# Last attention: the value products of two key tiles issued together

**Trace summary.** The page is one execution under the profiler, slowest core; times in us unless marked ns, Lnnn a source line. Parts: engine busy times, 40 slices in busy tenths (PEclk is TensorE's granted clock), DMA queues, the critical chain, the costliest instruction groups (busy, mean ns, idle before and its releaser), DMA issues.

```text
span 3276.7 us, 55606 instructions
## 1 busy us (share of the span) xinstructions
PE 2912.6 (89%) x20718; PEld 1616.3 (49%) x20844; DVE 2401.1 (73%) x5167; ACT 1792.0 (55%) x4719; POOL 1267.5 (39%) x1195
## 2 busy tenths in 40 slices
PE   4997899998797799999796799998499999999998
PEld 3993466666442466666443466665133333333332
DVE  8323898986586888987486766663788888888883
ACT  3112577776422577776322566663066767667776
POOL 0001898897101898988100111111223232323221
PEclk9658999999998899999898799999599999999999
DMA  5411111111000111111000111100334243433320
GB/s 144 109 29 71 24 24 36 33 26 36 19 0 20 23 25 35 24 36 35 19 0 23 52 39 39 36 20 23 107 94 120 77 124 83 115 93 110 99 80 15
DMA packets 166445, 173.61 MB, mean 53 GB/s; under 512 B 22620, under 2 KB 153990, under 8 KB 161670
## 3 DMA queue, kind: packets, MB, share of 16 engines
q1 hardware_dynamic: 159774, 166.86, 19.1%
q10 hardware_dynamic: 6400, 3.18, 0.4%
HBM read 85.34 MB, written 55.31 MB: 43 GB/s over the span
## 4 chain that ended last, share of the span: by engine, by line
PE 76%; DVE 11%; ACT 6%; issue 3%; DMA 1%; POOL 1%; SPq 0%; POOLq 0%; ACTq 0%; DVEq 0%
PE ps L486 7%; PE ps L1463 7%; PE ps L104 7%; PE ps L1438 6%; PE ps L1453 6%; PE ps L520 4%; PE ps L506 3%; PE ps L538 3%; PE ps L263 3%; PE ps L498 3%; PE ps L477 3%; PE ps L748 3%; PE ps L754 3%; PE ps L760 3%; DVE h_mx L1643 2%
## 5 line engine op out<-in xcount | busy, mean ns | idle before, releaser
L1643 DVE TENSOR_REDUCE h_mx<-ps 128x1 f32<-128x512 f32 x1024 | 646.2, 682 | 70.1 <-PE ps L1438 69.9
L1568 ACT ACTIVATE h_pt<-ps 128x512 f32<-128x512 f32 x1024 | 549.2, 601 | 221.2 <-PE ps L1453 219.7
L560 ACT ACTIVATE l_pm<-ps,l_nmx 128x128 f32<-128x128 f32 x1024 | 360.6, 378 | 206.3 <-DVE l_nmx L633 206.2
L1438 PE MATMUL ps<-h_ks,h_qs 96*128 96x512 bf16 x1024 | 398.0, 391 | 37.9 <-DMA h_ks<-in_ones 24.2
L1453 PE MATMUL ps<-h_qs,h_ks 96*128 96x512 bf16 x1024 | 387.4, 383 | 2.9 <-ACT h_pt L1568 2.6
L465 POOL TENSOR_TENSOR l_t<-l_t 128x1024 f32<-128x1024 f32 x128 | 302.4, 2362 | 52.7 <-DVE l_t L624 52.7
L486 PE MATMUL ps<-l_wq,R 128*128 128x512 f32 x512 | 261.7, 636 | 64.2 <-DVE l_t L624 44.1
L429 POOL TENSOR_TENSOR l_pm<-l_pm,l_rc 128x1024 f32<-128x1024 f32 x128 | 242.9, 1898 | 133.9 <-DVE l_rc L649 132.4
L1463 PE MATMUL ps<-h_pt,h_va 128*32 128x512 f32 x2048 | 273.2, 606 | 0.0
L458 POOL TENSOR_TENSOR l_t<-l_t,l_inv 128x1024 f32<-128x1024 f32 x128 | 243.6, 1903 | 0.0
L1453 PEld LDWEIGHTS ps<-h_qs,h_ks 96*128 96x128 bf16 x1024 | 98.7, 98 | 279.6 <-ACT h_pt L1568 171.3
(11 more groups left out here) (213 smaller groups left out, 6121.8 us busy)
## 6 DMA issues: line engine op xcount, KB each, us to landing
qk_scratch<-h_part SPq DMA_DIRECT2D x96, 384.0 KB, 3.6
h_qs<-qk_scratch SPq DMA_DIRECT2D x16, 1152.0 KB
h_ks<-qk_scratch SPq DMA_DIRECT2D x16, 1152.0 KB
c_w<-in_taps SPq DMA_DIRECT2D x32, 512.0 KB, 5.3
l_vs<-l_vt SPq DMA_DIRECT2D x32, 512.0 KB, 5.7
l_vs<-l_vt SPq DMA_DIRECT2D x32, 384.0 KB, 3.7
a_xin<-in_x SPq DMA_DIRECT2D x16, 256.0 KB, 5.6
s_scratch<-m_s SPq DMA_DIRECT2D x16, 256.0 KB, 2.0
```

The lines of the kernel that those rows point to most:

```text
L560: ins = a.e.activation(self.PM[:, k, w8, :], ps[:, 4 + half, 128 * (w8 % 4):128 * (w8 % 4) + 128], ACT.Exp, bias=self.nmx[:, k, w8:w8 + 1] ...
L1438: pe.e.matmul(ps[:, at % 3, :], QS[0:KR, k, h, 128 * qt:128 * qt + 128], KS[0:KR, k, h, :], start=True, stop=True).then_inc(self.seen, 1)
L1568: a.e.activation(self.PT[:, key % 2, j, n, :], ps[:, 3 + at % 3, :], ACT.Exp, scale=1.0 / math.sqrt(8.0)).then_inc(self.exp, 1)
L1643: v.e.tensor_reduce(mx[:, b % 2, u:u + 1], ps[:, at % 3, :], AX, ALU.max, negate=True).then_inc(self.maxed, 1)
```

**Timings so far.**

| | before |
|---|---|
| median of 3 runs | 3276.99 us (3274.91 to 3284.14) |
| the profiled execution: its own time | 3278.54 us |
| its span in the trace | 3276.7 us |
| mean granted TensorE clock | 0.936 |
| busy over the span: PE, DVE, ACT, POOL | 2912.6, 2401.1, 1792.0, 1267.5 us |
| busy from 2500 to 2700 us: PE, DVE, ACT, POOL | 194.36, 174.35, 139.78, 66.00 us |
| granted clock from 2500 to 3100 us | 1.00 |

**Computes.**

```python
H, hd = (NUM_HEADS, HEAD_DIM)          # 16, 8
def proj(W, bias):
    y = x @ W.T + bias
    return y.reshape(B, N, H, hd).transpose(0, 2, 1, 3)
q = apply_rope(proj(Wq, bq), rope)
k = apply_rope(proj(Wk, bk), rope)
v = apply_rope(proj(Wv, bv), rope)
scores = jnp.einsum('bhqd,bhkd->bhqk', q, k) / math.sqrt(hd)
probs = jax.nn.softmax(scores, axis=-1)
out = jnp.einsum('bhqk,bhkd->bhqd', probs, v)
out = apply_rope(out, -rope)
out = out.transpose(0, 2, 1, 3).reshape(B, N, DIM)
return out @ Wo.T + bo
```

**Modification.** At slot 3 of a key both value products of the key before are now issued, one after the other; at slot 7 none is.

```diff
                 if b < NB:
                     weigh(b, key, n, j)
                     maximum(b + 1, slot)
-                if j == 3 and (b < NB or key == 0) and 8 * b + key:
-                    apply((8 * b + key - 1) // 8, (8 * b + key - 1) % 8, n)
+                if j == 3 and n == 0 and (b < NB or key == 0) and 8 * b + key:
+                    for half in range(2):
+                        apply((8 * b + key - 1) // 8, (8 * b + key - 1) % 8, half)
```

**Outcome.** Run time went up by 1.3%.

| | before | after |
|---|---|---|
| median of the runs compared | 3280.42 us (4 runs, 3274.91 to 3284.14) | 3324.69 us (4 runs, 3322.16 to 3326.16) |
| the profiled execution: its own time, its span | 3278.54 us, 3276.7 us | 3326.16 us, 3324.4 us |
| ratio, 95% interval | | 1.0131 (1.0111 to 1.0151) |

The change makes the kernel slower by 44 us, 1.3%, by the medians. The two profiled executions already stand 8.6 us apart where the first value product starts (2394.8 and 2403.4 us), before any instruction that the change touches; from there to the end of the last value product it is 865.9 us before and 905.0 us after.

The account below looks back on a forecast made before the run. The prediction took TensorE as the bound in the last attention, with VectorE close behind and setting the pace after each double product. A mean loss of 0.2 us per group, times 128, added 25 us: 3302 us, range 3256 to 3324 us.

Parts of the forecast that it names:

- What is saved: TensorE, last attention: half the draining and slow-start costs goes, 0.25 us for each of 128 key pairs, at most 31 us.
- The hole on VectorE: Behind the double product VectorE outruns its stock of three score banks; its wait grows from 0.22 to 1.07 us.
- The plain group: Eight slots without other work: eight reductions and the hole take 6.1 us against 5.66 us, 0.45 us lost.
- The mean over all groups: 0.2 us lost per group, times 128; in about half, VectorE's divisions and folds at slots 2 and 3 fill the hole.
- the sum: Last attention: 0.2 us lost per group on the mean, times 128, 25 us more; only VectorE's hole was counted as added.
- The rival: TensorE stays the bound, VectorE catches up between products, most of 31 us arrives: about 3250 us; chance of faster 0.24.

**Why the prediction was right in direction and too small.**

- **What is saved.** The prediction took 0.25 us per pair of value products, for one slow start behind a score product less and one draining of the array less. That was right: the double product takes 1.86 us where two single ones took 2.00, and with both reader engines given half their work, a group of eight slots without other work fell from 5.65 to 5.41 us, 0.24 us.
- **The hole on VectorE.** It was to grow from 0.22 to 1.07 us per double product, because the product outlasts the three score banks that VectorE has in stock. Measured 0.95 us behind the product at slot 11 and 1.08 us behind the one at slot 51. Right.
- **The plain group,** eight slots without other work, was to take 6.1 us and lose 0.45 us. The terms given for it, eight reductions of 0.62 us and a hole of 1.07 us, add up to 6.03 us and a loss of 0.37 us. It took 5.96 us and lost 0.30 us (from 5.66). As forecast, the later reductions ran gapless, and the weight loads of TensorE's score products waited up to 0.48 us for them.
- **The mean over all groups** was the first term that was mis-sized: 0.2 us was taken, on the ground that about half of the groups have a division or a fold at slots 2 and 3, which fills the hole. Measured 2.16 us per sequence of eight groups, 0.27 us. By the program six of the eight groups have such work, not four; with their loss put at nothing the same rule gives 0.11 us on the mean, 14 us in all. So two errors lay against each other: the hole was filled more often than was counted, and those six groups lost 0.17 us on the mean all the same. With the exps halved in both kernels they lose 0.04 us, so most of that loss is not VectorE's. The group with the tanh, whose gate VectorE computes in the stretch where it has no slack, lost 0.85 us (5.93 to 6.78).
- **What the sum left out is ScalarE.** It reads the other product of each slot through a ring of three banks of its own, and stood idle for 1.96 us behind the double product at slot 51, where it had waited 1.03 us behind a single one. The prediction named VectorE alone. With the row maxima cut to half the columns in both kernels, so that VectorE can't be the limit, the change still cost 27 us (3262 to 3290); with the exps halved instead, 20 us (3276 to 3296); with both halved, nothing: 3260 to 3257 us. So the main cause of the 44 us is shown: the double product starves both engines that empty TensorE's banks, and each later holds TensorE back. The two shares, 17 us gone with the maxima halved and 24 us with the exps halved, add up to 41 us, close to the 47 us that go with both. They also lie in different groups: the plain group and the one with a fold at slot 3 are VectorE's, and three of the four with a division are ScalarE's.
- **The last sequence** was not in the sum either. It has no score products, so VectorE has no maxima there; it cost 7.7 us of the 39.1 us that the traces show. 3.3 us of that are a lower clock in the profiled execution. The other 4.4 us are ScalarE's for the most part: with the exps halved in both kernels this stretch takes 39.6 and 40.1 us, with full exps and full clock 41.9 and 46.3 us.
- **The rival** (TensorE stays the bound throughout, and most of 31 us arrives) would have been wrong even without the two engines' limits: with both halved only 3 us arrived. The value product at slot 31 had covered a chain from VectorE over GpSimd to ScalarE, whose last link waits 0.67 us; without it TensorE waits 0.53 us, and that group loses 0.45 us. The group with the tanh loses 0.26 us, with TensorE waiting 0.33 us for VectorE behind the gate. One group stays as it was, and five gain 0.15 to 0.25 us each.

Forecast 3302 us against 3277, +25 us; measured +44 us against 3280: 3324.69 us, just above the 3324 us at which the range ended. Of the 19 us between them, 6 us are the mean group (31.4 instead of 25), and 8 us the last sequence in the trace, the lower clock of that execution included; the other 5 us lie between what the traces and the medians show, and are within the spread of the runs. So the mechanism on VectorE was right and the direction with it; the size came out too small because half of the cause was missing, and it would have come out smaller still if the groups with other work had been counted right.

The Trainium skill says in "TensorEngine Tiling (Array Packing)", section PSUM Bottleneck, that tiling speeds up TensorE but not the emptying of PSUM, which may then become the bottleneck; it also advises to use both ScalarE and VectorE for it. This case's runs agree, with both engines in use: freeing VectorE gave 35 us of the changed kernel (3325 to 3290), freeing ScalarE 28 us.

Moving one short ScalarE instruction in the changed kernel, the copy of the finished products out of their bank, from after slot 7 to after slot 3 in three of the four groups of heads took the time from 3325 to 3307 us, with nothing changed on VectorE. The traces ascribe 9 us of the 17 us to it.

**What to carry to other kernels.**

Before long instructions are gathered on one engine, take for every engine that it feeds the time from the last item ahead of the block to the moment at which the first item behind it is ready, and compare it with the stock of that engine, at most ring depth times the time of one item. Here the last score product ahead of the block starts at 2729.53 us and the first one behind it is ready at 2732.35 us: 2.8 us, against three reductions of 0.61 us, leave about 1.0 us, and 1.08 us were measured. An engine that keeps up with its feeder has less in stock than the ring could hold: ScalarE ran dry at 2730.17 us already, and its hole was 1.96 us. That idle time is lost wherever the engine is nearly full over the rest of the period. Do the sum for all consumers, not only the busiest one by the profile: before the change VectorE was 87% busy and ScalarE 70%, and still freeing VectorE took 17 us off the cost of the change, and freeing ScalarE 24 us. And a long instruction between short ones may be covering another engine's latency; look at what waits behind the slot that it leaves.

**What the runs showed of the hardware.**

- Going from the score products (96*128 in the lines) to the value products on their tiles of 128 rows and 32 columns, and back, costs little here: 0.10 us on the way in (0.31 instead of 0.21 us from the start of a bf16 product to the next product) and about 0.14 us on the way out (1.00 us for a single value product, 0.86 us for the further one directly behind). That it is the change of the tiles that costs this was not tested apart. fp32 alone doesn't cost the 0.10 us: the transposes at 2713.87 us of the kernel before, fp32 products on 128*128, start 0.21 us behind the score product at 2713.66 us. The 0.86 us are four times the 0.21 to 0.22 us from one bf16 product of 512 columns to the next; that fp32 takes four passes is said by the Trainium skill in "FP8 and Floating Point Precision", section TensorE Precision Notes, and the trace agrees with it.
- In the last sequence of the changed kernel's profiled execution TensorE's clock fell to half for some microseconds. Windows of that kernel (length; busy time of PE, PEld, DVE, ACT, POOL; granted clock; DMA share; GB/s):

```profile
3280.00:3290.00 10.00, 8.56 (x50) 2.42 (x50) 0.55 (x2) 7.77 (x16) 0.00 (x0) 1.00 0.17 51
3290.00:3300.00 10.00, 8.06 (x30) 1.67 (x28) 0.69 (x1) 6.87 (x14) 0.00 (x0) 0.83 0.00 1
3300.00:3310.00 10.00, 8.49 (x46) 2.74 (x46) 0.81 (x3) 4.94 (x10) 0.00 (x0) 0.83 0.00 0
```

and its timeline there:

```profile
3293.70 3.60 PE L1463 MATMUL ps<-h_pt,h_va 128*32 128x512 f32 x16
...
3301.93 2.91 PE L1463 MATMUL ps<-h_pt,h_va 128*32 128x512 f32 x16
```

A granted clock between 0.5 and 1 in a window is a mixture of the two levels, 1.2 and 2.4 GHz. The two double products took 3.60 and 2.91 us instead of 1.92: 2.7 us more. Before the fall TensorE had been busy 8.56 of 10 us, waiting for ScalarE between its products. The kernel before (9.03 to 9.32 of 10 us busy at the same place) and the changed kernel with the early copy kept the full clock there, the latter although it was busy only 8.3 to 8.7 of 10 us. So did the changed kernel with half maxima, busy 8.48 of 10 us and then 7.54. That kernel has the same products and full exps in the last sequence, where there are no maxima to halve, so it gives the price of the fall: group by group it takes the same time, except the last two, which take 5.90 and 3.26 us where the changed kernel takes 8.23 and 4.24 us, 3.3 us in all. Why the one execution had the fall and the other not stays open, and so does whether the unprofiled runs had it.
